# Last-block row loads and part of the gated-row loads issued by ScalarE, and 24 identity transposes ahead of the long convolution

## The edit

Of the 8 row loads of the last block, SyncE keeps the first two of each channel half, and ScalarE issues the other two of each, between its last copies of the spectrum. Of the gated-row loads, ScalarE issues three inside its loop over the last three sums, one when all sums are gated, and three at the beginning of the third stage; 57 stay with SyncE. The loads made early (half 0) are those of 7 tiles instead of 8, and the groups of tiles that share a semaphore are cut differently. TensorE makes 24 transposes of the identity into a PSUM bank before it waits for the rows at the beginning of the long convolution; their result is not used.

```diff
--- before.py
+++ after.py
@@ -820,6 +820,13 @@
     half_tiles = lambda blk, h: range(blk.q + h * blk.half, blk.q + (h + 1) * blk.half)
     half_slice = lambda blk, h, at=0: slice(at + h * blk.half, at + (h + 1) * blk.half)
 
+    def last_rows(eng, k, which):
+
+        wait_for(eng, "short_filter", LAST + 1 + k)
+        for v in which:
+            at = (2 * BLOCKS[LAST].first + v) * BANDS + 2 * k
+            eng.dma_start(t["rows_sb"][at:at + 2, :, :], vx[:, k, v * STEP_TOK:(v + 1) * STEP_TOK]).then_inc(t["rows_in"], 16)
+
     with nc.Block() as block:
         @block.sync
         def _(sp):
@@ -912,10 +919,7 @@
             store_halves("x0T_dram", *FINAL, conv[:, 0:KT, columns_of(LAST)])
 
             for k in range(KT):
-                wait_for(sp, "short_filter", LAST + 1 + k)
-                for v in range(2 * BLOCKS[LAST].tiles):
-                    at = (2 * BLOCKS[LAST].first + v) * BANDS + 2 * k
-                    sp.dma_start(t["rows_sb"][at:at + 2, :, :], vx[:, k, v * STEP_TOK:(v + 1) * STEP_TOK]).then_inc(t["rows_in"], 16)
+                last_rows(sp, k, (0, 1))
             wait_for(sp, "store_vx", LAST - 1)
             for step in ("store_x2", "store_x0"):
                 wait_for(sp, step, LAST)
@@ -1310,8 +1314,13 @@
             take_spectrum(7)
             for e in range(6):
                 take_up(*FINAL, e)
-            for k in range(8, CHUNKS):
+            for k in range(8, 13):
                 take_spectrum(k)
+            last_rows(act, 0, (2, 3))
+            take_spectrum(13)
+            take_spectrum(14)
+            last_rows(act, 1, (2, 3))
+            take_spectrum(15)
 
         @block.gpsimd
         def _(pool):
@@ -1619,17 +1628,17 @@
                 last.then_inc(s["short_filter"], 1)
 
 
-GROUP_OF = (0, 1, 2, 2) + (3,) * 4 + (4, 4, 5, 5) + (6,) * 4
-HALF_EARLY = TILES // 2
+GROUP_OF = (0, 1, 2, 2) + (3,) * 3 + (4,) * 2 + (5,) * 3 + (6,) * 4
+HALF_EARLY, BY_SCALAR = 7, ((5, 1), (6, 0), (6, 1))
 X_LOADED, HALF_LOADED = 16 * (3 + 4), 16 * 2 * HALF_EARLY
 
 
-def load_yv(sp, t, i, half, h, done):
+def load_yv(eng, t, i, half, h, done):
 
 
     by_parity = t["y_rows_sb"][:, :, :].rearrange("p (u k) n -> p u k n", k=KT)
     at = (2 * i + h) * BANDS
-    sp.dma_start(t["yv_all"][:, i, half, h * STEP_TOK:(h + 1) * STEP_TOK], by_parity[at:at + BANDS, :, half, :]).then_inc(done, 16)
+    eng.dma_start(t["yv_all"][:, i, half, h * STEP_TOK:(h + 1) * STEP_TOK], by_parity[at:at + BANDS, :, half, :]).then_inc(done, 16)
 
 
 def long_convolution(nc, ctx, t):
@@ -1696,10 +1705,10 @@
             sp.wait_ge(gated, SUMS // 2)
             for i in range(HALF_EARLY):
                 for h in range(2):
-                    load_yv(sp, t, i, 0, h, first_half)
+                    if (i, h) not in BY_SCALAR:
+                        load_yv(sp, t, i, 0, h, first_half)
             sp.wait_ge(gated, SUMS)
-            for h in range(2):
-                load_yv(sp, t, 0, 1, h, t["tokens_in"][1])
+            load_yv(sp, t, 0, 1, 0, t["tokens_in"][1])
 
         @block.gpsimd
         def _(pool):
@@ -1713,6 +1722,8 @@
         @block.tensor
         def _(pe):
             mm, tp = nc.tensor.matmul, nc.tensor.transpose
+            for _ in range(24):
+                tp(bank[7][:, 0:TOK], ident[:, :], ident[:, :])
             pe.wait_ge(t["rows_in"], 16 * ROWS_LOADS)
             for b in range(BANKS):
                 wait(pe, step_taken[("act", "dve")[b % 2]], (b - 4) // 2 + 1)
@@ -1780,6 +1791,12 @@
                     act.wait_ge(blocks_over, 2 * m + r + 1)
                     wait(act, summed, m - 1)
                     s_.copy(turned_back[m % 2][:, 4 * r:4 * r + 4, :, :], step_bank[(2 * m + r) % 4][:, :].rearrange("p (s r n) -> p s r n", s=4, r=2)).then_inc(blocks_taken, 1)
+                if m == SUMS - 3:
+                    act.wait_ge(gated, SUMS // 2)
+                if m >= SUMS - 3:
+                    load_yv(act, t, BY_SCALAR[m - SUMS + 3][0], 0, BY_SCALAR[m - SUMS + 3][1], first_half)
+            act.wait_ge(gated, SUMS)
+            load_yv(act, t, 0, 1, 1, t["tokens_in"][1])
 
         @block.vector
         def _(dve):
@@ -1856,7 +1873,7 @@
             oflat = t["out"].rearrange("r c -> (r c)")
             for i in range(1, TILES):
                 for half in range(1 if i < HALF_EARLY else 0, KT):
-                    for h in range(2):
+                    for h in range(1 if i < 4 else 2):
                         load_yv(sp, t, i, half, h, yv_in[GROUP_OF[i]][0])
 
             def store(g, v):
@@ -1915,6 +1932,9 @@
         @block.scalar
         def _(act):
             s_ = nc.scalar
+
+            for i in range(1, 4):
+                load_yv(act, t, i, 1, 1, yv_in[GROUP_OF[i]][0])
 
             def copy_xT(g, v):
                 i, p = R * g + v, v % 2
```

## The program it belongs to

```python
def reference(x, ...):
    x = x + selective_scan(layernorm(x))      # heads of 64 x 128 states, gated by tokens
    x = x + ffn(layernorm(x))                 # token shift, r = sigmoid(.), k = relu(.)^2, r * (k @ W_v)
    x = x + long_convolution(layernorm(x))
    x = x + ffn(layernorm(x))                 # the same weights as above
    return x

def long_convolution(u):                      # the part around the change
    x0, x1, v = split(short_filter(u @ in_w + in_b), 3)
    vx = v * x1
    k = filter_mlp(positions) * decay         # a filter as long as the sequence
    y = irfft(rfft(vx, n=2 * L) * rfft(k, n=2 * L), n=2 * L)[..., :L]
    return (((y + vx * filt_bias) * x0).T) @ out_w + out_b
```

## The kernel as it stood

| what | value |
| --- | --- |
| two timed runs | 649.01 and 706.47 us, median 677.74 us |
| the profiled execution's own time | 647.31 us |
| its span on the slowest core (core 5) | 645.6 us |
| spans of the eight cores | 635.9 to 645.6 us |
| TensorE matmul busy | 566.6 us, 88% of the span |
| TensorE weight load busy | 474.0 us, 73% |
| VectorE busy | 400.9 us, 62% |
| ScalarE busy | 311.4 us, 48% |
| GpSimd busy | 305.8 us, 47% |
| chain that ended last: SyncE's queue at L1632 | 6% of the span |
| mean granted TensorE clock, dies 0 and 1 | 0.959 and 0.962 |

### Its profile

One profiled execution on the slowest core, in us unless ns is written; L12 is line 12 of the kernel. 1 busy time (PEld: TensorE's weight loads), 2 busy tenths in 40 slices (PEclk: granted clock), 3 DMA queues, 4 the chain that ended last, 5 costly groups with the idle time before them and its releaser, 6 DMA issues. The chain is left out here.

```text
span 645.6 us, 12279 instructions; the slowest of 8 cores (635.9 to 645.6 us)
## 1 busy us (share of the span) xinstructions
PE 566.6 (88%) x4036; PEld 474.0 (73%) x4036; DVE 400.9 (62%) x844; ACT 311.4 (48%) x682; POOL 305.8 (47%) x451
## 2 busy tenths in 40 slices
PE   3667787999999999999999998897689999589697
PEld 0356766888887888778887887776487886379586
DVE  4877644666675678766777766587435532147475
ACT  4767634444465454662565454484542233015253
POOL 3467256778785497537793765321000060035342
PEclk9967979999999999999999999998989999789799
DMA  8971195112110031013130125194489920222201
GB/s 217 327 177 64 29 268 156 43 42 84 42 42 17 26 115 42 16 33 101 42 100 1 34 67 196 37 258 115 95 199 249 297 74 8 36 37 35 68 33 50
DMA packets 50871, 62.47 MB, mean 97 GB/s; under 512 B 27589, under 2 KB 44743, under 8 KB 48263
## 3 DMA queue, kind: packets, MB, share of 16 engines
q1 hardware_dynamic: 50810, 61.69, 34.1%
HBM read 40.39 MB, written 14.75 MB: 85 GB/s over the span
## 5 line engine op out<-in xcount | busy, mean ns | idle before, releaser
L931 PE MATMUL bank<-w_bc,xnT 128*128 128x512 f32 x384 | 101.2, 407 | 4.0 <-PEq L149 4.0
L1166 ACT COPY turned_t<-bank 128x512 f32<-128x512 f32 x64 | 37.5, 585 | 112.9 <-PE bank L953 112.8
L931 PEld LDWEIGHTS bank<-w_bc,xnT 128*128 128x128 f32 x384 | 71.8, 193 | 18.9 <-issue 4.9
L1450 DVE TENSOR_TENSOR rot<-bank,params 128x512 f32<-128x512 f32 x64 | 43.9, 686 | 30.6 <-PE bank L931 16.0
L1337 POOL TENSOR_TENSOR turned_b<-rot 128x512 f32<-128x512 f32 x32 | 42.4, 1325 | 18.2 <-DVE rot L1451 18.2
L1356 POOL TENSOR_TENSOR scaled_t<-turned_t,el 128x512 f32<-128x512 f32 x32 | 43.4, 1356 | 5.6 <-ACT turned_t L1166 3.3
L1711 POOL TENSOR_TENSOR rows_signal<-rows_signal,out_b_sb 128x512 f32<-128x512 f32 x8 | 10.0, 1282 | 71.5 <-DMA rows_signal<-x_dram 71.5
L1451 DVE TENSOR_TENSOR rot<-bank,params 128x512 f32<-128x512 f32 x64 | 43.5, 679 | 0.0
L1054 PE MATMUL bank<-x2T,in_w 128*128 128x512 f32 (+1 forms) x180 | 38.5, 359 | 5.6 <-DVE conv L1538 4.5
L1337 POOL TENSOR_TENSOR turned_c<-rot 128x512 f32<-128x512 f32 x32 | 41.4, 1292 | 4.1 <-DVE rot L1451 4.0
L1157 ACT ACTIVATE own<-bound,params 128x128 f32<-128x128 f32 x128 | 40.9, 404 | 0.0
(11 more groups left out here) (292 smaller groups left out, 1439.0 us busy)
## 6 DMA issues: line engine op xcount, KB each, us to landing
el<-el_dram SPq DMA_DIRECT2D x16, 512.0 KB, 4.1
partial_dram<-filter_partial SPq DMA_DIRECT2D x2, 2048.0 KB, 11.6
spectrum_swapped<-filter_spectrum SPq DMA_DIRECT2D x8, 512.0 KB, 14.7
turn_out<-arg_turn_out SPq DMA_DIRECT2D x4, 1024.0 KB, 19.0
filter_spectrum<-partial_dram SPq DMA_DIRECT2D x3, 1024.0 KB
tokens_then_pick<-arg_x SPq DMA_DIRECT2D x4, 512.0 KB, 6.4
w_bc_raw<-arg_w_bc SPq DMA_DIRECT2D x1, 2048.0 KB, 14.3
taps<-arg_decay SPq DMA_DIRECT2D x2, 1024.0 KB
```

Of the source, the lines that this page charges most:

```text
L931: last = mm(p_bc[c][:, :], xnT[w.q % 2][p][:, k, :], w_bc[q][:, k, c * 1024 + g * W4:c * 1024 + (g + 1) * W4], start=(n == 0), stop=(n == ...
L1166: s_.copy(turned_t[g][c][:, :], p_tr[:, :]).then_inc(s[f"copy_{BC[c]}"], 1)
L1450: v_.tensor_tensor(heads(rot1[c][:, :]), heads(p_bc[c][:, :]), cos, ALU.mult)
```

## Measured

The kernel needs nearly the same time, 0.4% less.

| what | before | after |
| --- | --- | --- |
| median of the timed runs | 649.43 us (27 runs) | 647.07 us (28 runs) |
| ratio after / before | | 0.996, 95% interval 0.9943 to 0.9977 |
| the profiled execution's own time | 647.31 us | 646.48 us |
| its span on the slowest core | 645.6 us (core 5) | 644.8 us (core 3) |
| spans of the eight cores | 635.9 to 645.6 us | 637.5 to 644.8 us |

The kernel became faster by 0.4%, about 2.6 us, where 6.8 to 8 us were forecast.

What follows compares the result with a forecast made beforehand. The prediction took SyncE handing out small transfers one by one as the bound at both places. It summed 5.8 + 1 = 6.8 us off the profiled 647.31, or off 649.01: about 641 us, range 635 to 648.

Steps and rivals of the forecast that it cites:

- What bounds the kernel there: Gated-row loads before the projection: SyncE issues 64 without pause, about 0.93 us each; VectorE stands 7.02 us for an output slot.
- The 5.8 us for seven loads fewer in SyncE's queue: Before the projection: with 57 loads left on SyncE, loads and output stores end near 597.4 instead of 603.2 us.
- The stage boundary 5.1 us earlier: Before the projection: SyncE has 12 loads ahead of the boundary instead of 18, moving it from about 560.4 to about 555.3.
- The rows of the last block landing 2 us earlier: Ahead of the long convolution: ScalarE's four issues end near 465.4, the boundary is near 466, rows land some 2 us before 469.88.
- The transposes as an even trade: Long convolution's start: 24 transposes take about 5 us, end near 472 after the rows land, and give that back at full clock.
- The 1 us counted for this place: Long convolution's start: earlier rows and transposes together were counted as minus 1 us.
- The strongest way to the other side: Both queues: shared descriptor writing stretches SyncE's issues to 1.05 us, queue end unchanged, transposes and late copies cost 2 us: 650 us; no separate chance.

## Looking back

### Why the prediction was wrong

The forecast was 641 us, 6.8 us less than the profiled 647.31; measured were 2.6 us (ratio 0.996, 0.9943 to 0.9977). **The main cause: the small transfers of SyncE and ScalarE share what moves them, so loads handed to ScalarE did not leave the path that sets the end.** From the first of these loads to the first output store the bytes moved at 35.5 GB/s when SyncE issued all 64 and at 36.8 GB/s with seven issued by ScalarE. With ScalarE's seven gated-row loads left out altogether, the first output store came 42.3 us after the last gate, against 46.7 us with them and 48.9 us before the change.

- *What bounds the kernel there.* The prediction read a queue of SyncE that hands out 64 gated-row loads without a pause, about 0.93 us each, and output stores that wait behind the last. That was right, and is still so after: the same chain holds 6% of the span, and VectorE waits 7.26 us for the first store.
- *The 5.8 us for seven loads fewer in SyncE's queue. This step failed.* The prediction let SyncE's queue end 5.8 us earlier because it took 0.93 us for the price of issuing, which falls away with the issue. The price is that of moving 32 KB: SyncE's issue is long because what is ahead of it has not been worked off. On core 3, SyncE's 12 loads ahead of the boundary took 14.5 us (544.05 to 558.57), 1.21 us each, and with ScalarE's four beside them 16 loads took 0.91 us each, the old pace. In the mean over the cores, the first load to the first store took 59.1 us before, 56.9 after, and 52.5 with ScalarE's seven loads left out. So these seven cost 4.4 us of the 6.6 that their absence would give, 0.63 us each, against 0.92 for one of SyncE's own. The change kept 2.2 us. A load in the second queue costs less than one in the first because the two queues together are at times faster than one: on every core a window of 4 us with ScalarE's last loads in it shows 44 to 55 GB/s, where the kernel before shows 31 to 41. Some 10 to 20 GB/s more for 4 us is 40 to 80 KB, one to two and a half loads (an estimate), and what the seven fell short of their full price, 2.0 us, is two loads. Why the two queues are faster there and not elsewhere is open.
- *The stage boundary 5.1 us earlier (555.3 for 560.4 us).* Measured 2.0 us: TensorE's next stage began 4.75 us after the last gate, 6.80 before. It fell with the same step: with the seven loads left out the stage began after 1.67 us, 5.1 us earlier than before.
- *The rows of the last block landing 2 us earlier. This failed for the same reason.* The issues ended 1.9 us earlier (6.87 against 8.76 us after the first product of the last block) and the block boundary came 1.7 us earlier, as forecast. But with this part alone, without the transposes, the step products of the long convolution began 11.4 us after that first product, against 11.6 us, and that kernel took 1.0006 times the time before (0.9985 to 1.0027). With both queues filled its rows moved at 36 GB/s, as with one.
- *The transposes as an even trade.* The prediction had the 24 transposes end after the rows had landed and give that back in steps at full clock. Their length was forecast as 5 us and was 4.48 us on the slowest core; their trade came out even, since the step products ended 27.7 us after that first product with them and 27.6 us without. The 1 us counted for this place, rows and transposes together, was not there. A loss came that no step had named: on four of the eight cores, the slowest among them, TensorE's granted clock fell to 0.50 right after the step products, for over 3 us, and 1.3 us were lost. Without the transposes no core shows this, and the change as a whole then measured 0.9935 (0.992 to 0.9951) instead of 0.996; of that difference of 1.6 us the clock explains 0.65 us in the mean over the cores. Why the clock falls after a pause of 1.2 us in one kernel and not after the same pause in the other stays open.
- *The strongest way to the other side.* The prediction named 650 us for the case of a shared path that stretches SyncE's issues while both issue. It is what happened, but its sizes were off: it put the issues at 1.05 us and the queue's end where it was. They took 1.21 us, and the queue's end still came 2.2 us earlier. That the time shared was that of writing descriptors, as this rival had it, is not borne out: 128 rows of 16 bytes cost next to nothing. The rows to weigh it by were there: windows of the kernel before show 33 to 36 GB/s at both places. That the bytes per us were the same wherever SyncE issued back to back was a sign that not the issuing engine set the pace.

What is shown and what is not: that the shared cost goes by bytes is shown by two kernels. With ScalarE's loads cut to 4 rows of 256 bytes the first store came after 43.3 us, with 128 rows of 16 bytes after 42.6 us, with 128 rows of 256 bytes after 46.7 us. Which part of the path it is, is open. The DMA engines are not ruled out by their busy share of 0.16 to 0.21: it is a mean over 16, and 0.16 of 16 is as much as two or three of them busy all the time. The traces hold a hint that way: the landing of one of the last block's row loads is told by 3 updates of its semaphore, that of a gated-row load by 5, that of an output store by 16. If the number goes with the number of DMA engines that work on a transfer, both queues may have been using the same few; no run changed it, so this is not shown.

The Trainium skill, DMA: Bandwidth & Descriptors, section "Issuing engines are not separate DMA queues", says that transfers started by different engines end up on the same 16 DMA engines, and that starting them on several "will only save the time on the sequencer it takes to initiate the DMA". The runs agree with the first half, in that the loads of the two queues held each other up. On the second they go further: two thirds of the time that SyncE's sequencer seemed to spend on seven issues (4.4 of 6.6 us) was not saved, because it had been waiting and not initiating.

The Trainium skill, SBUF — State Buffer, section "Door 1: The DMA port swizzle", says that a transfer's bandwidth depends on how many of the 16 ports its partitions reach, and puts four neighbouring partitions such as 0 to 3 on one port. Each gated-row load reads four neighbouring partitions, and each of the last block's row loads writes two. That may be why they move at a tenth of the 344 GB/s that the large loads reached in one window of the kernel after (482 to 484 us, core 3), but no run here changed the partitions, so it is not shown. It can hardly be all of it: the row loads of the last block that ScalarE took write other groups of four partitions than SyncE's, and with both under way the pace was the same 36 GB/s.

### What to carry to other kernels

When a queue issues small transfers back to back, read GB/s in the windows where nothing else moves before counting its issues as cost. If the same GB/s shows at every such place, the queue may be waiting for the transfers, and then a second issuing engine moves little: here seven loads moved gave back a third of their price. Fewer bytes through that path shorten it, as the kernels with cut loads did; a second queue did so far less. Dummy work that keeps TensorE's clock up must be measured over the whole stage behind it: here the warm start was worth nothing and the clock fell later on some cores.

### What the runs showed of the hardware that was not expected

- An issue's length on SyncE says how full the path is: for the same 32 KB load it was between 537 and 2732 ns on the slowest core with ScalarE's full loads beside it, and between 537 and 1192 ns on that of the kernel with none:

```profile
L1642 SPq DMA_DIRECT2D yv_all<-gate_then_y_rows x57: 537/832/1192, 547.5 to 597.2; - x57
```

- The pace of these loads goes by bytes and not by rows or packets: seven loads of ScalarE with full rows held the first store up by 4.4 us, seven with as many rows of 16 bytes by 0.3 us (42.6 us from the last gate, 42.3 us without the loads), though ScalarE's queue counts 1444 packets with full and with thin rows.
- A second queue can raise the pace of such loads and need not: 44 to 55 GB/s for 4 us on every core with both queues asking for gated rows, against 31 to 41 before, but 36 GB/s with both queues filled with the last block's rows, as with one.
- TensorE's granted clock went from 1.00 to 0.50 in 9 of 28 cores right after the pause of 1.2 us behind the step products, when transposes had run ahead of these, and in none of 32 without them, though the pause was as long.
